# A four-block sequence model on eight cores: the loop's last ten items without two extra matmuls each

### Which function is being tuned?

```python
dt = softplus(x @ dt_w.T + dt_b);  A = -exp(log_A)          # per channel, per state
b, c = x @ B_w.T + B_b, x @ C_w.T + C_b
for t in range(256):
    h = exp(A * dt[t][..., None]) * h + (dt[t] * x[t])[..., None] * b[t][:, None, :]
    y[t] = (h * c[t][:, None, :]).sum(-1) + D_skip * x[t]
x = layernorm(x + y)
x = layernorm(x + real(ifft(fft(x) @ w)) + bias)
x = layernorm(x + time_mix(x))                               # RWKV-like: two decaying sums, a gate
x = layernorm(x + fp4_mlp(x))                                # 4-bit block quantised gate, up, down
```

### What was edited?

```diff
                 if i >= NU_BANK:
                     pe.wait_ge(state_ok, i - NU_BANK + 1)
-                if i >= N0 + 2:
-                    keep_warm(2, U_BANK[i % NU_BANK])
                 spread_to(bank[U_BANK[i % NU_BANK]], i, uu, part[:, 1, :, :], du3[:, 1, :, :]).then_inc(u_sp, 1)
```

### What did one profiled run look like?

One profiled execution on the slowest core, in us unless ns is written; L12 is line 12 of the kernel. 1 busy time (PEld: TensorE's weight loads), 2 busy tenths in 40 slices (PEclk: granted clock), 3 DMA queues, 4 the chain that ended last, 5 costly groups with the idle time before them and its releaser, 6 DMA issues.

```text
span 125.5 us, 1630 instructions; the slowest of 8 cores (123.0 to 125.5 us)
## 1 busy us (share of the span) xinstructions
PE 96.5 (77%) x504; PEld 53.1 (42%) x504; DVE 99.8 (80%) x163; ACT 60.9 (49%) x176; POOL 74.7 (60%) x95
## 2 busy tenths in 40 slices
PE   6834999959658858999997686973993797897780
PEld 4302345315433413334452253641982455364570
DVE  0139459999999999996689999985999888999500
ACT  4480573742944686425356632735086713332251
POOL 2026659455868677774826975499825704676722
PEclk9998599999977985555599999998599559999768
DMA  4970032400000000000000000000000000000011
GB/s 116 210 245 10 3 81 71 96 0 5 0 3 0 3 0 0 0 8 0 0 0 0 0 0 0 5 0 0 0 0 3 3 0 0 0 5 0 0 42 42
DMA packets 2265, 2.98 MB, mean 24 GB/s; under 512 B 464, under 2 KB 1872, under 8 KB 2256
## 3 DMA queue, kind: packets, MB, share of 16 engines
q1 hardware_dynamic: 2256, 2.87, 8.7%
HBM read 1.82 MB, written 0.26 MB: 17 GB/s over the span
## 4 chain that ended last, share of the span: by engine, by line
DVE 42%; PE 30%; issue 12%; DMA 5%; POOL 4%; ACT 3%; SPq 1%; POOLq 0%; DVEq 0%
PE bank L937 29%; DVE hh L713 11%; DVE bank L705 9%; DMA wq<-in_wq 5%; DVE hp L854 3%; DVE hn L856 2%; DVE pp L722 2%; POOL rstd L326 2%; POOL ve L324 2%; DVE ham L836 1%; DVE xn L813 1%; DVE xsc L809 1%; DVE hv L832 1%; DVE rec L788 1%; ACT av L451 1%
## 5 line engine op out<-in xcount | busy, mean ns | idle before, releaser
L316 POOL TENSOR_TENSOR pp<-hh,crep 128x512 f32<-128x512 f32 x27 | 35.7, 1325 | 16.2 <-DVE hh L713 15.4
L937 PE MATMUL bank<-du,sel 96*128 96x256 bf16 (+1 forms) x147 | 32.7, 357 | 9.1 <-DVE hh L713 8.9
L713 DVE TENSOR_TENSOR_SCAN hh<-av,bank 128x512 f32<-128x512 f32 x32 | 38.6, 1209 | 0.0
L705 DVE TENSOR_TENSOR bank<-bank,brep 128x512 f32<-128x512 f32 x32 | 21.9, 683 | 5.8 <-PE bank L937 5.8
L937 PEld LDWEIGHTS bank<-du,sel 96*128 96x128 bf16 x147 | 14.0, 109 | 27.4 <-DVE hh L713 13.1
L450 ACT ACTIVATE av<-bank,asc 128x255 f32<-128x255 f32 x24 | 11.5, 477 | 17.7 <-PE bank L937 17.4
L937 PE MATMUL bank<-pp,pick 128*32 128x256 f32 x128 | 12.2, 481 | 1.0 <-DVE pp L722 1.0
L451 ACT ACTIVATE av<-bank,asc 128x255 f32<-128x255 f32 x24 | 11.4, 474 | 0.0
L448 ACT ACTIVATE av<-bank,asc 128x510 f32<-128x510 f32 x8 | 5.5, 684 | 8.7 <-PE bank L937 8.7
L937 PE MATMUL bank<-x2T,wmix 128*128 128x128 f32 (+1 forms) x36 | 7.6, 370 | 2.1 <-ACT x2T L540 2.1
L937 PE MATMUL bank<-dtt,sel 128*128 128x512 f32 x8 | 5.1, 721 | 3.8 <-DVE dtt L688 3.8
(11 more groups left out here) (157 smaller groups left out, 180.1 us busy)
## 6 DMA issues: line engine op xcount, KB each, us to landing
du<-part SPq DMA_DIRECT2D x12, 64.0 KB, 2.0
mat<-in_mats SPq DMA_DIRECT2D x1, 640.0 KB, 8.1
wq<-in_wq SPq DMA_DIRECT2D x1, 560.0 KB, 6.7
first<-in_first SPq DMA_DIRECT2D x1, 341.0 KB, 3.1
out_rows<-yo SPq DMA_DIRECT2D x4, 64.0 KB, 1.6
mat<-in_mats SPq DMA_DIRECT2D x1, 192.0 KB, 3.2
pick<-in_pick SPq DMA_DIRECT2D x1, 46.0 KB, 6.4
```

Source lines behind the costliest of these rows:

```text
L316: nc.gpsimd.tensor_tensor(seqs(pp[i % NH][:, :]), seqs(hh[i % NH][:, :]), slots(crep, i), ALU.mult).then_inc(read_g, 1)
L705: nc.vector.tensor_tensor(driven, driven, slots(brep, i), ALU.mult).then_inc(drive_ok, 1)
L713: nc.vector.tensor_tensor_scan(hh[i % NH][:, :], av[i % NB][:, :], bank[U_BANK[i % NU_BANK]][:, :], 0.0, ALU.mult, ALU.add).then_inc(state ...
L937: return nc.tensor.matmul(o, lhsT, rhs, start=start, stop=stop, **kw)
```

### How fast was the old version?

| | before |
|---|---|
| time, median of 3 runs | 128.14 us (127.38 to 128.81) |
| the profiled execution | 127.27 us |
| its span on the slowest core (core 6) | 125.5 us |
| spans of the 8 cores | 123.0 to 125.5 us |
| mean granted TensorE clock, core 6 and core 3 | 0.847 and 0.855 |
| VectorE busy | 99.8 us (80%) |
| TensorE busy | 96.5 us (77%) |
| GpSimd busy | 74.7 us (60%) |

### Faster or slower?

The kernel now needs 3.2% less time.

The time fell from 128.25 to 123.77 us (medians of 4 runs each; 127.38 to 128.81 before, 123.56 to 124.15 after). The ratio is 0.968, with an interval of 0.962 to 0.973. Later runs of the same code gave a smaller gain, 0.975 (0.963 to 0.988); the two intervals overlap.

A forecast was written before the change was run, and what follows sets the result against it. VectorE should set the loop's pace, but TensorE with the extras at 1.2 GHz outran it from item 22. From 128.1 us, less 1.7 for the loop, plus 0.7 for a later clock, came 127.1 us, range 125.4 to 129.4.

The forecast's parts named there:

- 1.7 for the loop: Last twelve items of the scan loop: a gain of 1.7 us, from 2.3 us of waiting with 0.6 us left.
- 0.7 for a later clock: Around the loop's end: with fewer matmuls the clock rises later, perhaps only behind the loop; 0.7 us charged.
- the charge for the centred product: TensorE near item 25: the product still delays a loop with 0.3 us slack per pair; 0.6 us charged.
- the rest of the kernel at nothing: Behind the gate: the prediction's sum has no term for any change there.
- two extras at 1.2 GHz: From item 22: a pair takes TensorE about 5.0 us against VectorE's 3.42, making VectorE wait 2.3 us in all.
- Its base: Whole kernel: the time before the change, 128.1 us, from which the sum starts.

### Why the prediction had the mechanism right and the sum wrong

The main cause of the gain is the wait that the extra matmuls made in the loop. TensorE's clock is at 1.2 GHz from about item 16 to about item 25, and in the items 22 to 25 two extra matmuls of 512 columns per item make TensorE slower than VectorE. Without them the stretch from the scan of item 20 to the last scan took 20.74 us instead of 22.96, and VectorE's wait for the spread fell from 2.1 to 0.1 us in the mean of the cores. With the extras taken out of items 22 to 26 alone the kernel took 0.975 of the time before; with them out of items 27 to 31 alone, 1.003 (0.998 to 1.008). The first half alone costs measurable time, because there the clock is low: in a run with all extras in and six more matmuls near the end of the kernel, the clock rose at 55.6 us instead of near 61 on one core, and the wait there was 1.0 us instead of 2.3; on another core it fell again before the loop ended, and the extras of item 31 cost 0.97 us too.

The prediction said 127.1 us, which is 128.1 less 1.7 for the loop plus 0.7 for a later clock; the measured time was 123.77 us. In the means of the profiles the change was -3.1 us where the sum had -1.0. Of the 2.1 us between them, 0.5 are the charge for the centred product, 0.4 the charge for the clock, and 1.2 (0.15 and 1.0 in the last two stretches) were counted at nothing. So the step that failed most is that the sum ended at the gate: it put the rest of the kernel at nothing without a reason, and there the last stretch alone became 1.0 us shorter.

- The prediction said that two extras at 1.2 GHz make a pair of items 5.0 us on TensorE against VectorE's 3.42, and that 2.3 us of waiting come from there. Right: the loop got 2.2 us shorter. The weight loads of two extras in a row stand 0.43 us apart at this clock (53.90 and 54.33 us on core 6), a little less than the 0.48 us that the prediction took. The Trainium skill, in "TensorE: Matmul & The Clock Gate", section "Wait — 56ns, not 53.3ns?", gives 426.7 ns from start to start for 512 columns at the lower clock; the trace agrees (0.43 us).
- It charged 0.6 us for the centred product, which it took to delay the loop even without extras. Wrong: VectorE waited 0.1 us in all. The product took 1.91 us of TensorE at 59.43 us on core 7. But there are three u banks, so the u spread of an item may run as soon as the scan three items back is done, and it is needed only one scan later, 1.7 us. TensorE had that lead, and it took up all of the product but 0.1 us. The prediction looked at the slack of a pair and not at the lead already built up.
- It charged 0.7 us for a clock that rises later, perhaps only behind the loop. It was right that the clock costs time ahead of the gate, and wrong on how. The clock rose at the same time as before (59.6 to 63.3 us; 60.2 to 63.2 before) and then fell again (66.4 to 70.1 us), on core 7 behind 6.80 us in which TensorE was busy for 3.91 us. The x2T products behind the loop then took 3.78 us instead of 1.99. The gate came only 0.82 us later behind the last scan in the mean (3.77 instead of 2.95): on seven of eight cores before, the products were done 0.96 us ahead of the end of the last scan, so that much of their loss cost nothing. The next stretch, from the gate to the fourth silu, was 0.5 us shorter, so the two together cost 0.3 us and not 0.7.
- It counted nothing behind the gate. There 1.0 us was won: before, on five of eight cores the clock fell around the end of the last h requantisation, and from there to the end took 7.5 to 7.8 us; on the three others it did not fall there, and the same work took 6.1 us. Without the extras it took 6.1 us on all cores. With all extras in and six more matmuls in the tail to keep TensorE busy, the last stretch was also 6.1 us on all cores. So its length goes with the clock; why the clock no longer falls there when the loop's extras are out stays open.
- Its base: the profiled execution of before took 127.27 us, 1 us less than the median of its runs, so a sum over the profile leaves that out. In a second comparison, beside a kernel before of 126.1 us, the ratio was 0.975, or about 3.1 us; the 4.5 us of the first comparison are at the upper end, and a part of them is chance. Of the profiles' difference another 0.4 us lies ahead of item 20, in code that did not change.

How much of the gain behind the loop follows from the shift in time alone stays open. Two spare scans on VectorE that made the loop 1.9 us later, without extras, cost 2.8 us by the end on cores 0 to 3, so a shift can cost more than itself; but the kernel's time was 0.988 (0.980 to 0.996) of before, so only about half of the gain was lost, and the short last stretch stayed on three of these four cores. With the extras taken out of items 27 to 31 alone the loop was as late as before and the last stretch was still short. Where the clock falls behind the gate is not settled by where the loop ends alone.

### What carries over to other kernels?

In this kernel matmuls that only keep TensorE busy cost nothing that could be measured where it idled at 2.4 GHz, and 2.2 us of VectorE's waiting where it ran at 1.2. Read the granted clock and the other engine's wait for TensorE stage by stage before judging such matmuls as a group. Before charging a one-time burst of work to a pipeline, look at the lead that its buffers hold, not only at the slack per item: here a lead of 1.7 us took up nearly all of a burst of 1.9 us. Where the clock changes several times in a kernel, a shift of the work moves the later changes too, so a sum over one stage should get a wide range for what stands behind it.

### What did the runs show of the hardware?

At 1.2 GHz TensorE was busy for 6.49 of 7.90 us (46.2 to 54.1 us, core 7, extras out) and the clock stayed at 0.50; it rose at 63.3 us, after 8.79 busy of 9.20 us:

```profile
46.20:54.10 7.90, 6.49 (x34) 2.27 (x34) 7.90 (x11) 5.01 (x11) 5.71 (x6) 0.50 0.00 0
54.10:63.30 9.20, 8.79 (x46) 3.86 (x46) 9.08 (x12) 4.26 (x14) 6.81 (x7) 0.50 0.01 3
63.30:70.10 6.80, 3.91 (x34) 1.47 (x32) 6.80 (x10) 4.65 (x15) 5.04 (x5) 1.00 0.00 0
```

With the extras in, it was busy for all of the 9.10 us ahead of the rise (core 3, with the extras out of items 27 to 31 alone) and the rise, at 63.1 us, came no earlier. Whether the extras of items 22 to 26 ever bring the upper clock sooner is not settled: with them, three cores of one profile (that with six more matmuls in the tail) rose at 55.3 to 56.3 us and the other cores of three profiles at 59.7 to 63.2 us; without them no core of any profile rose ahead of 59.2 us. In items 27 to 31 the extras did hold the upper clock: with them alone it stayed up through the gate on seven of eight cores, without them it fell ahead of the gate on all eight, and yet the stretches behind item 20 sum to the same within 0.3 us.
